# Projecting fp32 unit vectors in four 32-row groups instead of split fp16 pairs in two 64-row groups

### What does this kernel compute?

```python
def _features(x, omega, quad_nodes, quad_weights):      # x: heads of 16 channels
    xn = x / jnp.maximum(jnp.linalg.norm(x, axis=-1, keepdims=True), 1e-12)
    proj = jnp.einsum('bhtd,rhdm->rbhtm', xn, omega)    # R=2, M=32: 64 features a head
    s = quad_nodes[:, None, None, None, None]
    sqrt_2s = jnp.sqrt(2.0 * jnp.maximum(s, 0.0))
    arg = jnp.clip(proj * sqrt_2s - s, -20.0, 20.0)
    feat = jnp.exp(arg) / np.sqrt(M).astype(np.float32)
    feat = feat * jnp.sqrt(jnp.maximum(quad_weights, 0.0))[:, None, None, None, None]
    ...

qkv = x @ Wqkv + bqkv                    # 16 heads of 16 channels each
qf, kf = _features(q, ...), _features(k, ...)
# causal sums over the tokens, in chunks of 128: state of k features x v and of k features
out_ch = (qf . kv_cur) / jnp.maximum(qf . k_cur, 1e-6)
x = _layernorm(x + out @ Wout + bout)
x = _layernorm(x + ffn(x))               # [x, -x] -> 1024 -> 1024 -> 256, relu between
```

### What was edited?

The unit vectors are no longer split. TensorE transposes `xn` itself, 16 fp32 transposes in a sequence: four for each of q and k in each half of the channels. A transposed tile of 128 rows holds four pairs of heads with 32 channels each. ScalarE copies the first of these tiles out of PSUM and VectorE the other three. Omega stays fp32, with the pair's 32 x 128 block on the 32 rows of its place in the tile, and four fp32 matmuls project the four pairs, one in each group of 32 rows, each into its own bank. There are four such quads (q and k of the first half, q and k of the second), with a whole tile of the MLP's second layer after each. The scaling of omega at the start, with its transposes, its diagonal matrices and its split, is gone. The scores of a half wait once, for all eight feature tiles of that half.

```diff
-        om = sb("om", [P, 2, PAIRS, P], F16)
+        om = sb("om", [P, 2, P])
...
-        xs = sb("xs", [P, TT, PAIRS, 2, 2, 2 * HD], F16)
-        xnT = sb("xnT", [P, 2, T], F16)
+        xnT = sb("xnT", [P, 2, 2, T])
...
+QUADS = ((0, 0), (1, 0), (0, 1), (1, 1))
...
+def use_turn(w, half):
+    return 10 + w + 2 * half
+
+
+def use_feat(quad, g):
+    return 14 + 4 * quad + g
...
-USES = 60
+USES = 56
```

ScalarE:

```diff
+            def turned(w, half, a):
+                n = use_turn(w, half)
+                filled(act, n, a)
+                act.activation(xnT[:, w, half, :], ring[n % RING][:, :], ACT.Copy
+                               ).then_inc(ring_drained[n % RING], 1)
...
                 if a is not None:
-                    for t in range(TT):
-                        act.wait_ge(xn_ready, a * TT + t + 1)
-                        act.activation(xs[:, t, :, :, 0, :].rearrange("p g w c -> p w g c"),
-                                       xn[:, t, :].rearrange("p (w g c) -> p w g c", w=2, c=2 * HD),
-                                       ACT.Copy).then_inc(xn_high, 1)
-                if f is None:
-                    act.wait_ge(om_ready, 1)
-                else:
+                    turned(0, 0, a)
+                if f is not None:
                     for m in (0, 1):
                         hidden(m, f)
-                for p in range(PAIRS):
+                for quad, (w, half) in enumerate(QUADS):
                     if a is not None:
 
-                        for w in range(2):
-                            n = use_feat(p, w)
+                        for g in range(4):
+                            n = use_feat(quad, g)
                             filled(act, n, a)
-                            act.activation(feat[:, p, w, :], ring[n % RING][:, :], ACT.Relu,
-                                           bias=col(TOP), scale=col(SCALES + p)
+                            act.activation(feat[:, 4 * half + g, w, :], ring[n % RING][:, :], ACT.Relu,
+                                           bias=col(TOP), scale=col(NEG_SQRT2S)
                                            ).then_inc(ring_drained[n % RING], 1)
-                        for w in range(2):
-                            taken(use_feat(p, w), a)
-                            act.activation(feat[:, p, w, :], feat[:, p, w, :], ACT.Exp,
+                        for g in range(4):
+                            taken(use_feat(quad, g), a)
+                            act.activation(feat[:, 4 * half + g, w, :], feat[:, 4 * half + g, w, :], ACT.Exp,
                                            bias=col(BIAS_K if w else BIAS_Q), scale=-1.0
                                            ).then_inc(feat_exp, 1)
-                    if f is not None and p % 2:
-                        hidden(2 + p // 2, f)
+                    if f is not None:
+                        hidden(2 + quad, f)
```

VectorE:

```diff
-                if f is None:
-                    split_omega()
-                else:
+                if f is not None:
                     hidden_first(range(2, HT), f)
                 if a is not None:
-                    for t in range(TT):
-                        dve.wait_ge(xn_high, a * TT + t + 1)
-                        for w in range(2):
-                            tt(xs[:, t, :, w, 1, :],
-                               xn[:, t, w * EMBED:(w + 1) * EMBED].rearrange("p (g c) -> p g c", c=2 * HD),
-                               xs[:, t, :, w, 0, :], ALU.subtract).then_inc(xs_ready, 1)
+                    turned(1, 0, a)
                 if f is not None:
                     hidden(0, f)
                 if a is not None:
-                    turned(0, a)
+                    turned(0, 1, a)
+                    turned(1, 1, a)
                 if f is not None:
                     hidden(1, f)
```

TensorE:

```diff
-            def turn_pair(p, a):
-
-                n = use_turn(p)
+            def turn_xn(w, half, a):
+
+                n = use_turn(w, half)
                 bank_free(n, a)
                 for t in range(TT):
-                    ins = turn(ring[n % RING][:, t * P // 2:(t + 1) * P // 2].bitcast(F16),
-                               xs[:, t, p, :, :, :].rearrange("p w s c -> p (w s c)"), ident16[:, :])
+                    ins = turn(ring[n % RING][:, t * P:(t + 1) * P],
+                               xn[:, t, EMBED * w + P * half:EMBED * w + P * (half + 1)], ident[:, :])
                 ins.then_inc(ring_filled[n % RING], 1)
 
-            def project_pair(p, a):
-
-
-                taken(use_turn(p), a)
-                for part in range(2):
-                    for w in range(2):
-                        n = use_feat(p, w)
-                        if part == 0:
-                            bank_free(n, a)
-                        rows = slice(64 * w, 64 * w + 64)
-                        ins = mm(ring[n % RING][:, :], om[rows, part, p, :], xnT[rows, p % 2, :],
-                                 start=(part == 0), stop=(part == 1))
-                        if part:
-                            ins.then_inc(ring_filled[n % RING], 1)
+            def project_quad(quad, a):
+
+
+                w, half = QUADS[quad]
+                taken(use_turn(w, half), a)
+                for g in range(4):
+                    bank_free(use_feat(quad, g), a)
+                for g in range(4):
+                    n = use_feat(quad, g)
+                    rows = slice(2 * HD * g, 2 * HD * (g + 1))
+                    mm(ring[n % RING][:, :], om[rows, half, :], xnT[rows, w, half, :], start=True, stop=True
+                       ).then_inc(ring_filled[n % RING], 1)
...
-                    if c == 0:
-                        pe.wait_ge(feat_ready, a * 2 * PAIRS + 2 * p + 2)
+                    if c == 0 and j == 0:
+                        pe.wait_ge(feat_ready, (a * 2 + half + 1) * PAIRS)
...
                 if a is not None:
-                    pe.wait_ge(xs_ready, (a + 1) * 2 * TT)
-                    turn_pair(0, a)
-                    turn_pair(1, a)
+                    pe.wait_ge(xn_ready, (a + 1) * TT)
+                    for half in range(2):
+                        for w in range(2):
+                            turn_xn(w, half, a)
                 if f is None:
-                    pe.wait_ge(om_ready, 1)
+                    pe.wait_ge(om_loaded, 16 * OM_LOADS)
                     pe.wait_ge(w_loaded, 32)
                 else:
                     hidden1(1, f, range(6, HT))
-                for p in range(PAIRS):
+                for quad in range(4):
                     if a is not None:
-                        if 0 < p < PAIRS - 1:
-                            turn_pair(p + 1, a)
-                        project_pair(p, a)
+                        project_quad(quad, a)
                     if f is not None:
-                        hidden1(2 + p // 2, f, halves[p % 2])
+                        hidden1(2 + quad, f, range(HT))
```

More of the change, by code:

```diff
@@ L43 @@
 LN_SCALE = 2.0 ** -32
-XN_SCALE = 2.0 ** 14
-OM_SCALE = 2.0 ** 14
 X_SCALE = 2.0 ** 11
@@ L63, in use_v @@
     return 3 + 2 * t
[L66 to L71, removed]
+QUADS = ((0, 0), (1, 0), (0, 1), (1, 1))
[3 more added lines that the diff above has]
+    return 14 + 4 * quad + g
 def use_score(c, half, odd):
-    return [(34, 36), (40, 42), (46, 48), (53, 55)][c][half] + odd
+    return [(30, 32), (36, 38), (42, 44), (49, 51)][c][half] + odd
 def use_kf(c, half):
-    return (38, 44, 51)[c] + half
+    return (34, 40, 47)[c] + half
 def use_proj(c):
-    return (50, 57, 58, 59)[c]
-USES = 60
+    return (46, 53, 54, 55)[c]
+USES = 56
 TURNS = USES // RING
@@ L143, in build @@
         bout_sb = sb("bout_sb", [P, EMBED])
-        om = sb("om", [P, 2, PAIRS, P], F16)
+        om = sb("om", [P, 2, P])
         ident = sb("ident", [P, P])
-        ident16 = sb("ident16", [P, P], F16)
         causal = sb("causal", [P, P])
@@ L181, in build @@
         y = sb("y", [P, TT, EMBED])
[L184 to L188, removed]
         stage = h1[:, :, :, :].rearrange("p k s t -> p (k s t)").bitcast(U8)
@@ L207, in build @@
         om_cleared = sem("om_cleared")
[L208 to L211, removed]
         ln_asked = sem("ln_asked")
@@ L231, in build @@
         xn_ready = sem("xn_ready")
-        xn_high = sem("xn_high")
-        xs_ready = sem("xs_ready")
         feat_exp = sem("feat_exp")
@@ L279, in build @@
         NODE, WEIGHT, C2, SQRT2S, TOP, BIAS_Q, BIAS_K, HI_Q, LO_Q, T0, T1, T2 = range(12)
-        SCALES = 12
-        POW2 = 20
+        NEG_SQRT2S = 12
         SGN, SAB, SRAW, G0, G1, G1N, FINAL = 28, 31, 34, 37, 38, 39, 40
@@ L298, in _ @@
             sp.wait_ge(om_cleared, 1)
-            for prod in range(4):
+            for g in range(4):
                 for hl in range(2):
                     for r in range(R):
-                        at = 2 * HD * prod + HD * hl
-                        sp.dma_start(om_raw[at:at + HD, :, FD * hl + M * r:FD * hl + M * (r + 1)],
```

(68 more changed lines are left out.)

### What does the profiler show before the change?

One profiled execution on the slowest core, in us unless ns is written; L12 is line 12 of the kernel. 1 busy time (PEld: TensorE's weight loads), 2 busy tenths in 40 slices (PEclk: granted clock), 3 DMA queues, 4 the chain that ended last, 5 costly groups with the idle time before them and its releaser, 6 DMA issues.

```text
span 1579.8 us, 34704 instructions
## 1 busy us (share of the span) xinstructions
PE 1442.4 (91%) x13208; PEld 878.7 (56%) x13208; DVE 1170.9 (74%) x2653; ACT 729.2 (46%) x1282; POOL 313.8 (20%) x544
## 2 busy tenths in 40 slices
PE   4789989999898999999899998999989899998977
PEld 2454736547374664746556374654736556374644
DVE  5586777868777686777868678686877868678663
ACT  1637255362734626264372724536264372724521
POOL 5322040401304021030402204031030401204010
PEclk8699999999999999999999999999999999999989
DMA  4000000000000000000000000000000000000000
GB/s 107 14 2 14 2 27 0 13 13 13 13 0 28 2 14 13 1 27 2 19 8 13 13 0 27 0 15 14 1 27 0 16 14 14 13 0 14 2 14 14
DMA packets 23400, 21.44 MB, mean 14 GB/s; under 512 B 4648, under 2 KB 22952, under 8 KB 23336
## 3 DMA queue, kind: packets, MB, share of 16 engines
q1 hardware_dynamic: 23072, 20.45, 4.0%
q10 hardware_dynamic: 264, 0.00, 0.0%
HBM read 12.06 MB, written 8.39 MB: 13 GB/s over the span
## 4 chain that ended last, share of the span: by engine, by line
issue 72%; POOL 17%; PE 6%; DVE 2%; ACT 1%; POOLq 1%; DMA 1%; SPq 0%; DVEq 0%
POOL xn L379 3%; PE fring L980 2%; POOL xres L390 2%; POOL rn L376 2%; POOL rn_t L372 2%; POOL rn_t L374 2%; POOL y L401 2%; POOL rn_t L370 2%; PE fring L992 1%; POOL y L404 1%; POOLq L115 1%; ACT feat L499 1%; ACT feat L504 1%; PE ring L938 1%; DMA bqkv_sb<-in_bqkv 1%
## 5 line engine op out<-in xcount | busy, mean ns | idle before, releaser
L980 PE MATMUL fring<-h,w 128*128 128x512 f16 x2048 | 486.8, 385 | 0.0
L980 PEld LDWEIGHTS fring<-h,w 128*128 128x128 f16 x2048 | 189.2, 99 | 262.2 <-issue 61.9
L401 POOL TENSOR_TENSOR y<-y,mv 128x512 f32<-128x512 f32 x30 | 31.7, 1057 | 1049.8 <-DVE rs L559 1049.8
L703 DVE TENSOR_TENSOR probs<-ring,causal 128x512 f32<-128x512 f32 x256 | 162.8, 683 | 79.9 <-PE ring L1032 79.8
L938 PE MATMUL ring<-wqkv_sb,xT 128*128 128x512 f32 (+1 forms) x512 | 181.7, 509 | 14.0 <-issue 10.8
L499 ACT ACTIVATE feat<-ring,cst 128x512 f32<-128x512 f32 x256 | 187.9, 800 | 11.7 <-PE ring L1015 11.5
L825 DVE TENSOR_SCALAR feat<-feat,cst 128x512 f32<-128x512 f32 x128 | 69.9, 546 | 152.1 <-ACT feat L504 152.1
L436 ACT ACTIVATE h<-fring 128x512 f16<-128x512 f32 x192 | 115.9, 604 | 130.8 <-PE fring L980 108.3
L504 ACT ACTIVATE feat<-feat,cst 128x512 f32<-128x512 f32 x256 | 173.9, 748 | 0.0
L653 DVE SCALAR_TENSOR_TENSOR h<-fring,h 128x512 f16<-128x512 f32 x192 | 129.7, 687 | 55.2 <-ACT h L436 51.0
L1032 PE MATMUL ring<-feat 64*128 64x128 f32 x2048 | 152.1, 288 | 4.9 <-DVE feat L825 4.7
(11 more groups left out here) (138 smaller groups left out, 2032.2 us busy)
## 6 DMA issues: line engine op xcount, KB each, us to landing
x_land<-in_x SPq DMA_DIRECT2D x16, 512.0 KB, 3.3
out<-y SPq DMA_DIRECT2D x16, 512.0 KB, 2.9
h<-in_k SPq DMA_DIRECT2D x1, 1024.0 KB, 8.3
wqkv_sb<-in_Wqkv SPq DMA_DIRECT2D x1, 768.0 KB, 6.4
h<-in_k SPq DMA_DIRECT2D x1, 512.0 KB, 6.8
bqkv_sb<-in_bqkv SPq DMA_DIRECT2D x1, 384.0 KB, 8.0
xln<-in_omega SPq DMA_DIRECT2D x16, 16.0 KB, 4.2
wout_sb<-in_Wout SPq DMA_DIRECT2D x1, 256.0 KB, 2.7
```

Source lines behind the costliest of these rows:

```text
L703: tt(probs[:, 2 * half + odd, :, :], ring[n % RING][:, :].rearrange("p (h t) -> p h t", h=4), causal[:, :].unsqueeze(1).to_broadcast([P, 4 ...
L980: ins = mm(fring[n % F_RING][:, :], w1[:, k, m * P:(m + 1) * P], h0[:, k, part, :], start=(k + part == 0), stop=(k == HT - 1 and part == 1))
```

### How fast was the old version?

| | before |
|---|---|
| median of 3 runs | 1582.33 us (1580.96 to 1582.6) |
| profiled execution | 1581.94 us, span 1579.8 us |
| mean granted clock of TensorE | 0.969 of full speed |
| TensorE matmul busy | 1442.4 us (91%), 13208 instructions |
| VectorE busy | 1170.9 us (74%) |
| ScalarE busy | 729.2 us (46%) |
| GpSimd busy | 313.8 us (20%) |

### What happened to the run time?

New time over old: 1.0158, so slower.

The changed kernel takes 1606.34 us (median, 1604.91 to 1609.57) against 1581.88 us for the kernel before in the same comparison: 1.0158 times as long, 95% interval 1.014 to 1.0175. It is slower by about 24 us, where 16 us less had been forecast. The profiled execution took 1606.87 us.

What follows compares the result with a forecast made beforehand. ScalarE was taken to set the pace in the feature stage, so only its start could move: net 0.6 us in each of 15 sequences (9 us) plus 7 us in the first, 16 us less; predicted 1566 us, range 1550 to 1578.

Steps and rivals of the forecast that it cites:

- The feature stage stays at 22.2 us, since ScalarE fills it.: From a sequence's first Relu to its last Exp, ScalarE is filled with the same operations and shapes: 22.2 us, unchanged.
- TensorE's saved work turns into waiting.: Inside the feature stage, TensorE's savings from no fp16 transposes and one projection pass become waiting; no time gained there.
- Behind the last feature stand sixteen score matmuls instead of four, 0.6 us more.: End of the feature stage: the second half's scores wait for the whole quad, an estimated 0.6 us more per sequence.
- The 2.15 us wait for the split goes away.: Start of the feature stage: TensorE's wait for VectorE's splitting subtraction, about 2.15 us in each of 15 sequences, should go.
- The sixteen transposes, less what the projection gives back, cost 1.0 us of it, so the first Relu comes 1.2 us sooner.: Start of the feature stage: transposes 1.4 us more, projections give back 0.4 us; first Relu some 1.2 us sooner.
- The rival that the prediction named: Copies hold the first projection over 2 us longer; each sequence loses 0.5 us, ending at 1590 us; slower given 0.1.
- Half of the first sequence's 13.5 us wait goes, 7 us.: First sequence: the scaling of omega also goes, so half of TensorE's 13.5 us wait for the split, 7 us, is saved.

### Why was the prediction wrong?

The main cause: in each loop pass TensorE waits 2.7 us without a break for the last features, its granted clock falls from 1.00 to 0.50, and its work there runs at half speed for 3.4 us (in three of the 14 passes for 6.8 us). With the wait filled by eight useless matmuls, so that its end stays and only the clock holds, the changed kernel took 1581.7 us instead of 1606.3 us, and a pass 1.73 us less. Against the kernel before, measured beside each, that is 1.0014 times its time (1.0002 to 1.0025) instead of 1.0158 times, so the clock is nearly the whole of the loss. The Trainium skill, in "TensorE: Matmul & The Clock Gate", section "What's actually happening", says that the throttled state is the default, that activity releases it, and that its rate is half; this case's trace agrees: in one pass of the changed kernel the clock is 0.91 in the 2 us in which TensorE does nothing and 0.50 in the next 2 us.

That the kernel without this loss comes out even with the kernel before, and not 16 us ahead, has a second cause: the start of the feature stage gained nothing (below). And the kernel before loses its clock too, at its 2.15 us wait for the split, in 7 of 14 passes and for about 1.6 us each (24.1 instead of 22.5 us from the first transpose to the first scores). The changed kernel keeps its clock there in all 14. So by an estimate from these rows, some 11 us of the time before were such a loss, and with the clock held in both loops the kernel with the eight matmuls would be the slower one by some 13 us.

Point by point, with what the prediction said first:

- "The feature stage stays at 22.2 us, since ScalarE fills it." Right: from the first Relu at 803.95 us to the end of the last Exp at 825.96 us it took 22.0 us. (Three of the four MLP evictions lie in it; the fourth begins as the last Exp ends, in both kernels.)
- "TensorE's saved work turns into waiting." Right in fact, and the step that failed, because the waiting was put at no cost; it cost 1.73 us in each pass by the clock. TensorE has less to do beside ScalarE's 22 us, so it comes to the scores early. They now wait once for all eight tiles of a half, so the idle time lies in one piece of 2.7 us instead of under 0.5 us. With these waits made pair by pair again, the longest piece was 0.9 us; the profiled execution took 1571.8 us, with a mean clock of 0.981 over the span and no fall in 13 of 14 passes; other executions of the same code had lower mean clocks, down to 0.968, and took up to 1591.8 us (median 1577.1 us).
- "Behind the last feature stand sixteen score matmuls instead of four, 0.6 us more." Right at the full clock: they took 1.16 us in the kernel with the eight matmuls, where the four had taken 0.49 us. At half clock they took 2.08 us.
- "The 2.15 us wait for the split goes away." Right: the transposes begin 2.3 us sooner after the start of the MLP's second layer, 6.04 us instead of 8.36 us.
- "The sixteen transposes, less what the projection gives back, cost 1.0 us of it, so the first Relu comes 1.2 us sooner." Wrong: the step was mis-sized. From the first transpose to the first Relu the changed kernel takes 4.92 us. In the kernel before, with the clock held, the path takes 2.06 us, so it grew by 2.9 us and not by 1.0 us. Of the terms, the transposes were right: sixteen fp32 ones keep TensorE 1.74 us where eight fp16 ones kept it 0.45 us, 1.3 us more against 1.4 us forecast. The first projection then waits 1.0 us for the copies on VectorE, which the sum had left out. And from the start of the projection to the Relu it is 1.13 us instead of 0.65 us, 0.5 us more where 0.4 us was to be given back. That takes back all of the 2.3 us. The rival that the prediction named, copies that hold the first projection over 2 us longer, came close: it starts 2.4 us later (3.79 us instead of 1.42 us), but only 1.0 us of that is the wait for the copies. It explains why nothing was gained, not the loss.

The rows of the 2.06 us, with the clock held, and the window behind this wait (length, busy time of PE, PEld, DVE, ACT and POOL with the number of instructions, granted clock of TensorE, DMA share, GB/s):

```profile
600.78 0.62 PE L1001 MATMUL ring<-ident,xs 128*128 128x128 f16 x8 [2.14 <-DVE xs L810]
...
602.84 0.78 ACT L499 ACTIVATE feat<-ring,cst 128x512 f32<-128x512 f32 x1
```

```profile
601.00:603.00 2.00, 2.00 (x18) 0.80 (x15) 0.72 (x3) 0.70 (x2) 0.00 (x0) 1.00 0.77 262
```

The prediction read its rows from another pass, in which the clock had fallen behind the same wait; there the path takes 3.47 us:

```profile
882.00:884.00 2.00, 2.00 (x12) 0.95 (x12) 0.82 (x2) 0.00 (x0) 0.00 (x0) 0.57 0.79 250
```

- "Half of the first sequence's 13.5 us wait goes, 7 us." Too high: the loop begins 3.9 us sooner. The wait is still 11.0 us, now for the unit vectors from GpSimd.
- A second difference, which the prediction did not have, looked costly in the trace and cost nothing. The gaps called "issue" at the start of the loop's pass rose from 10.8 to 28.5 us. With 60 more wait instructions, all long satisfied, ahead of the loop, so that its code lies elsewhere, the changed kernel fetched 19 packets of code instead of 136, the gaps ahead of the q, k, v projection all but vanished, and the time did not fall (1609.3 us); TensorE then waited for VectorE's layer norm instead (16.2 us where it had been 2.1 us). The kernel before with the same edit fetched 137 instead of 56 and took the same time, 1.0006 (0.9993 to 1.0018).

What stays open: when exactly the clock falls. In the kernel before, waits of the same 2.15 us lost the clock in 7 of 14 passes; with only the merged wait of the scores added to that kernel, it fell in 13 of 14, which together with scores that end 0.75 us later made it 16 us slower. So the merged wait costs time in either kernel, though not at the same place.

### What carries over to other kernels?

Where another engine sets the pace, work taken from TensorE becomes idle time, and what counts is in how long a piece it lies: read the granted clock in the windows behind TensorE's waits (here it fell behind waits of 2.7, 2.15 and once of 0.86 us), put work of TensorE into it, or let it begin with the part of its data that is there. Before taking a duration from one pass of a loop, look at the clock of that pass, and compare several; here one path took 3.47 us in a pass with the clock at 0.57 and 2.06 us in a pass with the clock held. And a gap that a profile shows is a cost only if nothing beside it ends later, which moving it shows faster than arguing does.

### What did the runs show of the hardware?

- Useless work can pay: eight fp16 matmuls of 512 columns in a wait, 1.9 us of TensorE's time in each pass, made the kernel 24.6 us faster (1581.7 instead of 1606.3 us).
- Behind an unbroken wait of 2.7 us the clock fell in 14 of 14 passes, for 3.4 us in eleven of them and for 6.8 us in three; the passes with the longer stretch took 97.3 to 97.7 us, the others 94.6 to 96.5 us. Behind a wait of 2.15 us, in the kernel before, it fell in 7 of 14.
- Whether the clock falls behind a short wait differs from pass to pass and from run to run: the kernel with the waits pair by pair took from 1571.8 to 1591.8 us in ten runs, with mean clocks from 0.981 down to 0.968.
- Four fp32 matmuls of 32 rows and 512 columns in the four row groups let the next group start 1.07 us later (802.82 to 803.89). On 128 rows, with 60 instructions ahead of the loop and so without gaps, the q, k, v projections of three chunks took 8.07 us for six matmuls of 512 columns and six of 256, so 0.90 us for 512; four in a row would be 3.6 us, and the packing gives 3.4 times. The Trainium skill, in "TensorE: Matmul & The Clock Gate", section "Measured speedup vs the span model", has 3.07 times for four row tiles of 512 columns; this trace is somewhat above it.
